# Attention's side products at other units, with VectorE's copies ahead of the row maximum

**Profiler page.** One profiled execution on the slowest core, in us unless ns is written; L12 is line 12 of the kernel. 1 busy time (PEld: TensorE's weight loads), 2 busy tenths in 40 slices (PEclk: granted clock), 3 DMA queues, 4 the chain that ended last, 5 costly groups with the idle time before them and its releaser, 6 DMA issues.

```text
span 117.8 us, 2669 instructions; the slowest of 8 cores (116.8 to 117.8 us)
## 1 busy us (share of the span) xinstructions
PE 105.3 (89%) x936; PEld 70.8 (60%) x940; DVE 88.4 (75%) x213; ACT 69.8 (59%) x216; POOL 48.1 (41%) x103
## 2 busy tenths in 40 slices
PE   5888959999899989999987997989988999889990
PEld 2246726476676655766545753766856699644980
DVE  0236749777678867999686759898799999678852
ACT  4014479689798877899797956243443206534830
POOL 0000063356665573779386700004797795000000
PEclk9999999999999999999999999999999999999999
DMA  2990999960000000000000000000000000000002
GB/s 42 212 230 17 176 291 338 317 243 8 0 3 6 0 0 0 8 0 0 0 8 0 0 6 0 0 0 0 0 0 8 0 0 0 0 0 0 0 6 89
DMA packets 1981, 5.91 MB, mean 50 GB/s; under 512 B 432, under 2 KB 1584, under 8 KB 1840
## 3 DMA queue, kind: packets, MB, share of 16 engines
q1 hardware_dynamic: 1680, 5.40, 15.5%
q10 hardware_dynamic: 288, 0.33, 1.8%
HBM read 5.47 MB, written 0.26 MB: 49 GB/s over the span
## 4 chain that ended last, share of the span: by engine, by line
PE 66%; DVE 18%; issue 5%; ACT 4%; DMA 4%; DVEq 0%; ACTq 0%
PE psum L695 13%; PE psum L735 11%; PE psum L715 9%; PE psum L143 6%; DVE neg_max L456 4%; DMA X<-x_dram 4%; PE psum L675 3%; PE psum L1376 3%; DVE s L1054 3%; PE psum L1266 2%; PE psum L241 2%; DVE xj L976 2%; DVE a L1043 2%; PE psum L665 2%; PE psum L1447 2%
## 5 line engine op out<-in xcount | busy, mean ns | idle before, releaser
L390 POOL TENSOR_SCALAR probs<-probs,recip 128x256 f32<-128x256 f32 x64 | 29.7, 485 | 24.5 <-DVE recip L462 24.5
L571 ACT ACTIVATE probs<-psum,neg_max 128x256 f32<-128x256 f32 x64 | 29.7, 478 | 2.4 <-DVE neg_max L456 2.3
L456 DVE TENSOR_REDUCE neg_max<-psum 128x4 f32<-128x1024 f32 x16 | 19.5, 1221 | 3.4 <-PE psum L695 3.2
L695 PE MATMUL psum<-cd,qq 64*128 64x256 f32 x128 | 18.0, 396 | 0.2 <-ACT qq L580 0.2
L735 PE MATMUL psum<-pT,z 128*64 128x256 f32 x128 | 17.2, 391 | 0.9 <-DVE pT L486 0.9
L143 PE MATMUL psum<-idle 128*128 128x512 bf16 x42 | 12.5, 436 | 2.8 <-ACT probs L571 1.2
L715 PEld LDWEIGHTS psum<-ident,probs 64*128 64x128 f32 x256 | 9.4, 138 | 7.6 <-issue 7.6
L950 POOL TENSOR_TENSOR rs<-r,s 128x256 f32<-128x256 f32 x15 | 11.5, 774 | 4.7 <-ACT r L1177 2.2
L735 PEld LDWEIGHTS psum<-pT,z 128*64 128x64 f32 x128 | 8.1, 136 | 8.9 <-issue 4.1
L571 ACT ACTIVATION_READ_ACCUMULATOR probs<-psum,neg_max 128x1 f32 x64 | 13.3, 208 | 0.0
L695 PEld LDWEIGHTS psum<-cd,qq 64*128 64x128 f32 x128 | 12.0, 186 | 1.8 <-ACT qq L580 0.6
(11 more groups left out here) (146 smaller groups left out, 164.3 us busy)
## 6 DMA issues: line engine op xcount, KB each, us to landing
params_sb<-params_dram SPq DMA_DIRECT2D x1, 3888.0 KB, 16.4
cd<-ctx_dram SPq DMA_DIRECT2D x2, 256.0 KB, 7.0
params_sb<-params_dram SPq DMA_DIRECT2D x1, 322.5 KB, 7.2
params_sb<-params_dram ACTq DMA_DIRECT2D x1, 260.0 KB, 5.4
X<-x_dram SPq DMA_DIRECT2D x1, 256.0 KB, 4.3
out_dram<-X SPq DMA_DIRECT2D x2, 128.0 KB, 1.8
params_sb<-params_dram ACTq DMA_DIRECT2D x1, 65.0 KB, 4.1
state_sb<-state_dram SPq DMA_DIRECT2D x1, 32.0 KB, 3.3
```

The lines of the kernel that those rows point to most:

```text
L390: nc.gpsimd.tensor_scalar(row, row, recip[:, s, n:n + 1], 1.0, ALU.mult, ALU.mult)\
L456: nc.vector.tensor_reduce(neg_max[:, g % 2, :], both_scores(g), mybir.AxisListType.X, ALU.max, negate=True)\
L571: nc.scalar.activation(probs[:, g % PROBS, h, q, :], scores(g, h)[:, q * C:(q + 1) * C], ACT.Exp, bias=neg_max[:, s, n:n + 1], accum_out=s ...
L695: ins = nc.tensor.matmul(scores(g, h)[:, q * C:(q + 1) * C], qq[HALF[h], m, v, q * P:(q + 1) * P], cd[HALF[h], m, :], start=True, stop=True)
```

**Timings so far.**

| | us |
|---|---|
| time, median of 3 (119.31 to 122.17) | 119.56 |
| the profiled execution: its own time | 119.56 |
| its span (slowest core) | 117.8 |
| TensorE busy in the span | 105.3 (89%) |
| VectorE busy | 88.4 (75%) |
| ScalarE busy | 69.8 (59%) |
| one row maximum (L456, VectorE) | 1.22 |
| one exponential (L571, ScalarE) and its read of the sum | 0.48 and 0.21 |
| one half of pT copied by VectorE (L486) / by ScalarE (L596) | 0.69 / 0.59 |
| one row of probabilities scaled by GpSimd (L390) | 0.49 |
| granted TensorE clock, mean of the slowest core | 1.0 |

**Reference program.**

```python
xn = groupnorm(input) * gamma + beta
q = einsum('oc,ncs->nos', Wq, xn) + bq
kv = einsum('od,nds->nos', Wkv, context) + bkv
att = softmax(einsum('nhqc,nhkc->nhqk', q * scale, k * scale))
y = einsum('nhqk,nhkc->nhqc', att, v)
x = input + einsum('co,nos->ncs', Wo, y) + bo
...
xa = ln(x, ln1_w, ln1_b)                      # RWKV time mixing
sx = shift(xa) - xa
t = tanh((xa + sx * maa_x) @ maa_w1)
...                                           # five mixes, scan over tokens, gate, second residual
```

**Change tried.** Seven parts. In the ramp, the third qq product precedes the first scores, both wz copies go to ScalarE and stand ahead of its first exponentials, the output bias is summed behind the second scores, and two groups of three filler matmuls (keep_clock) are gone. Side products move: z of sample 2 from unit 8 to 5, z of sample 3 from 12 to 9, qq 5 from 5 to 4, the layer norm's turn from 13 to 12. VectorE copies every qq and z ahead of the row maximum. The residuals of samples 0 and 1 are added whole in units 5 and 9. The first half of the layer norm follows one unit earlier. The low input's differences come one unit before its sums. At the end VectorE scales the last row of probabilities, and sample 2's residual follows the last pT copy.

```diff
 PAIR_SAMPLES = [slice(0, 2), slice(2, 4)]
 
 
-def low_inputs(nc, dve, shared, pair):
+def low_differences(nc, dve, shared, pair):
+
+    for c in range(CT):
+        shared.norm1.diff(nc, dve, c, PAIR_SAMPLES[pair], CT * pair)
+
+
+def low_sums(nc, dve, shared, pair):
 
     N1 = shared.norm1
     samples, done = PAIR_SAMPLES[pair], CT * pair
-    for c in range(CT):
-        N1.diff(nc, dve, c, samples, done)
     for c in range(CT):
         dve.wait_ge(N1.diff_done, done + c + 1)
         difference, _, token = N1.tokens_before(c, samples)
...
     first_added = sem("first_added")
     residual_added = sem("residual_added")
 
-    IN_SLOT = {1: ("z", 1), 3: ("qq", 4), 5: ("qq", 5), 6: ("qq", 6), 7: ("qq", 7), 8: ("z", 2), 12: ("z", 3),
-               13: ("ln", 0)}
-
-    RESIDUALS = {5: (0, 0), 6: (0, 1), 9: (1, 0), 10: (1, 1)}
-    TAKEN_FIRST = (5, 6, 12)
+    IN_SLOT = {1: ("z", 1), 3: ("qq", 4), 4: ("qq", 5), 5: ("z", 2), 6: ("qq", 6), 7: ("qq", 7), 9: ("z", 3),
+               12: ("ln", 0)}
+
+    RESIDUALS = {5: 0, 9: 1}
 
     def product_banks(kind, n):
-        if kind == "qq" and n in (1, 3):
+        if kind == "qq" and n in (1, 2, 3):
             return (banks[2], banks[3]) if n == 1 else (spare, banks[6])
         return turned
...
             pool.wait_ge(recip_ready, 2 * g + h + 1)
             for q in range(QT):
                 n = 2 * h + q
+                if g == UNITS - 1 and n == 2 * QT - 1:
+                    break
                 row = probs[:, g % PROBS, h, q, :]
                 nc.gpsimd.tensor_scalar(row, row, recip[:, s, n:n + 1], 1.0, ALU.mult, ALU.mult)\
                     .then_inc(norm_ready, 1)
...
 
         take("qq", 0)
         take("qq", 1)
+        take("qq", 2)
         row_max(0)
-        take("qq", 2)
-        dve.wait_ge(z_folded, 1)
-        nc.vector.tensor_copy(wz[:, :, 1, :], z_fold[1]).then_inc(wz_by_dve, 1)
+        row_max(1)
+        dve.wait_ge(bias_out_summed, 1)
         nc.vector.tensor_tensor(out_bias[:, :], par0("bo"), bias_out, ALU.add).then_inc(out_bias_ready, 1)
         invert_sums(0, 0)
-        row_max(1)
+        take("z", 0)
         invert_sums(0, 1)
-        dve.wait_ge(out_bias_ready, 1)
-        take("z", 0)
-        invert_sums(1, 0)
         take("qq", 3)
         for g in range(UNITS):
             m, v = divmod(g, HP)
             if g > 0:
                 take_pT(g - 1)
             if g in RESIDUALS:
-                add_residual(*RESIDUALS[g])
-            if g == UNITS // 2 + 3:
+                for part in range(2):
+                    add_residual(RESIDUALS[g], part)
+            if g == UNITS // 2 + 2:
 
                 dve.wait_ge(residual_added, 2)
                 norm1.moments(nc, dve, X, 0)
-            if g == UNITS // 2 + 4:
+            if g == UNITS // 2 + 3:
                 norm1.normalise(nc, dve, X, 0)
-            if g in IN_SLOT and g in TAKEN_FIRST:
+            if g in IN_SLOT and IN_SLOT[g][0] != "ln":
                 take(*IN_SLOT[g])
             if g + 2 < UNITS:
                 row_max(g + 2)
-            if g in IN_SLOT and g not in TAKEN_FIRST:
+            if g in IN_SLOT and IN_SLOT[g][0] == "ln":
                 take(*IN_SLOT[g])
             if g + 1 < UNITS:
                 if g == UNITS - 2:
-                    low_inputs(nc, dve, shared, 0)
-                for h in range(2) if g > 0 else (1,):
+                    low_sums(nc, dve, shared, 0)
+                for h in range(2):
                     invert_sums(g + 1, h)
-            if g == UNITS - 1:
-                for part in range(2):
-                    add_residual(B - 2, part)
+                if g == UNITS - 3:
+                    low_differences(nc, dve, shared, 0)
+        n = 2 * QT - 1
+        dve.wait_ge(recip_ready, 2 * UNITS)
+        last = probs[:, (UNITS - 1) % PROBS, 1, QT - 1, :]
+        nc.vector.tensor_scalar(last, last, recip[:, (UNITS - 1) % 2, n:n + 1], None, ALU.mult).then_inc(last_norm, 1)
         take_pT(UNITS - 1)
-        for part in range(2):
-            add_residual(B - 1, part)
+        for m in (B - 2, B - 1):
+            for part in range(2):
+                add_residual(m, part)
         dve.wait_ge(residual_added, B)
         norm1.moments(nc, dve, X, 1)
...
 
         take("qq", 0)
         take("qq", 1)
+        take("qq", 2)
+        act.wait_ge(z_folded, 1)
+        for h in range(2):
+            nc.scalar.copy(wz[:, :, h, :], z_fold[h]).then_inc(wz_ready, 1)
         exps(0, 0)
-        take("qq", 2)
         exps(0, 1)
-        act.wait_ge(z_folded, 1)
-        nc.scalar.copy(wz[:, :, 0, :], z_fold[0]).then_inc(wz_by_act, 1)
+        take("z", 0)
         exps(1, 0)
-        take("z", 0)
+        take("qq", 3)
         exps(1, 1)
-        take("qq", 3)
         for g in range(UNITS):
             m, v = divmod(g, HP)
             if g > 0:
...
                 take(*IN_SLOT[g])
             if 0 < g < UNITS - 1:
                 exps(g + 1, 1)
-            if m == B - 2 and v == 3:
+            if g == UNITS // 2 + 2:
                 norm1.inverse_std(nc, act, shared.eps, 0)
         act.preload_act_table(ACT.Tanh)
         take_pT(UNITS - 1)
...
             if g in IN_SLOT:
                 wait_taken(*IN_SLOT[g])
             for h in range(2):
-                pe.wait_ge(norm_ready, 4 * g + 2 * h + 2)
+                if g == UNITS - 1 and h == 1:
+                    pe.wait_ge(norm_ready, 4 * g + 2 * h + 1)
+                    pe.wait_ge(last_norm, 1)
+                else:
+                    pe.wait_ge(norm_ready, 4 * g + 2 * h + 2)
                 for k in range(QT):
                     for q in range(QT):
                         for r, rows in enumerate(HALF):
...
 
         product("qq", 0)
         product("qq", 1)
+        pe.wait_ge(qq_bias_ready, 2)
+        product("qq", 2)
         score(0)
-        wait_taken("qq", 0)
-        product("qq", 2)
         pe.wait_ge(loaded0[2], 16)
 
-        pe.wait_ge(qq_bias_ready, 2)
-        for v in range(HP):
-            for rows in HALF:
-                nc.tensor.matmul(bias_out[rows], wo[:, v, :], bv[:, v:v + 1], start=v == 0, stop=v == HP - 1,
-                                 skip_group_check=True)
+        wait_taken("qq", 2)
         for v in range(HP):
             for h, copy in HALF_PAIRS:
                 ins = nc.tensor.matmul(z_fold[h][HALF[copy], v, :], wv[HALF[h], v, :], wo[HALF[h], v, :],
...
         ins.then_inc(z_folded, 1)
         score(1)
 
-        pe.wait_ge(probs_ready, 4)
-        shared.keep_clock(nc, banks[1], 3)
-        pe.wait_ge(wz_by_act, 1)
-        pe.wait_ge(wz_by_dve, 1)
-        wait_taken("qq", 2)
+        pe.wait_ge(wz_ready, 2)
+        for v in range(HP):
+            for rows in HALF:
+                ins = nc.tensor.matmul(bias_out[rows], wo[:, v, :], bv[:, v:v + 1], start=v == 0, stop=v == HP - 1,
+                                       skip_group_check=True)
+        ins.then_inc(bias_out_summed, 1)
+        wait_taken("qq", 0)
         product("z", 0)
         pe.wait_ge(out_bias_ready, 1)
         product("qq", 3)
...
                 if g > 0:
                     attend(g - 1)
                 turn(g)
-            if g == 0:
-
-                pe.wait_ge(probs_ready, 8)
-                shared.keep_clock(nc, banks[2], 3)
         attend(UNITS - 1)
 
     return Layer(sync, gpsimd, vector, scalar, tensor)
...
         nc.vector.tensor_scalar(N1.xa[:, 0, PAIR_SAMPLES[1], 1:L + 1], by_sample(turn1[0][:, P:T]),
                                 vec["ln1_w"][:, 0:1], vec["ln1_b"][:, 0:1], ALU.mult, ALU.add)\
             .then_inc(N1.affine_done, 1)
-        low_inputs(nc, dve, shared, 1)
+        low_differences(nc, dve, shared, 1)
+        low_sums(nc, dve, shared, 1)
         mix_difference("v", 1, 0)
         for c in range(CT):
             mix_difference("k", c, 0)
```

More of the change, by code:

```diff
@@ L331, in attention @@
     qq_bias_ready = sem("qq_bias_ready")
-    wz_by_act = sem("wz_by_act")
-    wz_by_dve = sem("wz_by_dve")
+    wz_ready = sem("wz_ready")
+    bias_out_summed = sem("bias_out_summed")
     out_bias_ready = sem("out_bias_ready")
@@ L340, in attention @@
     norm_ready = sem("norm_ready")
+    last_norm = sem("last_norm")
     turned_ready = sem("turned_ready")
```

**Effect.** Faster: a run takes 1.2% less time than it did.

The changed kernel took 118.06 us (median of 4 runs, 117.40 to 118.24) against 119.45 us before. Its ratio to the kernel before is 0.988, 95% interval 0.984 to 0.993: 1.4 us less. The spans tell of more: the median core went from 117.25 to 115.1 us, 2.2 us less. So there are two questions: which parts gave the 2.2 us, and what took 0.8 us of them back.

A forecast was written before the change was run, and what follows sets the result against it. TensorE was taken to bound attention from about 18 to 69 us, with a ScalarE chain in the ramp before it; 1.4 + 0.9 + 0.2 - 0.1 + 0.1 = 2.5 us off 119.56 gave 117.1 us, range 116.2 to 118.5.

The forecast's parts named there:

- The sum for the work: Whole kernel: 1.4 + 0.9 + 0.2 - 0.1 + 0.1 = 2.5 us gained, from 119.56 to 117.1 us.
- the ramp: Before the first unit: z starts near 14.7, third scores near 16.2, fourth near 18.8, leaving about 1.4 us of gain.
- the 16 units and the end: Product units gain 0.9 and 0.2 us, lose 0.1 us to a late transposed copy; the end gains 0.1 us at most.
- the fillers stood in idle time: Ramp: the fillers that go were in the idle time ahead of z and the fourth scores.
- the thinner ramp would keep TensorE's clock: Ramp: the idle time left without the fillers is estimated too short to cost clock.
- The copies ahead of the maximum: Product units: transposes' waits for a qq copy, 0.9 us, and for z, 0.2 us, go when the copy precedes the maximum.
- the split low input: At the end: with the last row scaled by VectorE, shortens work TensorE's low product hides; 0.1 us at most.
- the last row that VectorE scales: At the end: with the split low input, shortens work TensorE's low product hides; 0.1 us at most.
- The strongest way to the other side: Units: maximum 0.5 to 1.1 us later delays transposes, seven units lose 0.4 us each, ramp gives nothing: 121.5 us.

**Why the prediction was right in direction and a microsecond low.**

The forecast was 117.1 us, 2.5 us less than before; 118.06 us came, inside the range of 116.2 to 118.5 us. The main cause of the gain is the shorter ramp ahead of the first unit, 1.6 of the 2.2 us by which the median core's span shrank. The sum for the work (2.5 us against 2.2 us of span) was near partly by luck: the ramp was put too low, the 16 units and the end too high (1.1 us against 0.55 us). And 0.8 us that the time lost against the span was not in it.

- **Main cause of the gain: the ramp.** Forecast was 1.4 us, by taking two copies out from among ScalarE's first exponentials and dropping two filler groups. With the old ramp put back into the changed kernel the median core's span is 116.7 us against 115.1: 1.6 us of the 2.2 us. Taking only the fillers out of the kernel before shortened the span by 0.8 us, so half of the ramp's gain is fillers that stood on the chain; the other half goes by subtraction to the order, which no run tried with the fillers kept. That the fillers stood in idle time, as I had put it, was wrong: in the kernel before, two matmuls of the first group held the first z product from 16.07 to 16.66 us, and the second group ran in front of the fourth scores for 0.75 us. That the thinner ramp would keep TensorE's clock held: the granted clock stayed at 1.0 there, the full 2.4 GHz.

- **The copies ahead of the maximum.** The forecast took 1.1 us from the old waits of the transposes for VectorE's copies of qq and z, and those waits did disappear. Yet the units and the end together, that is the changed kernel with the old ramp against the kernel before, gave only 0.55 us of span. With all seven copies put behind the maximum, at their new units, the span grew by 2.7 us and the kernel took 121.0 us; the transposes then waited 3.0 us for copies, where the kernel before had 1.1 us of such waits. That is no measure of what the change did to the order, as the kernel before already had three of the seven copies ahead of the maximum. It does show that at the new units, with a whole residual in front of two of the z copies, the order is needed more than before. What the moves of products and residuals cost or gave by themselves no run shows; the split low input, next, accounts for 0.45 us of what is missing.

- **The step that failed in the units: the split low input.** I had it, together with the last row that VectorE scales, as hidden work, 0.1 us of gain at most. The low input's differences, put one unit before its sums, stand on VectorE ahead of the transposed copy of unit 13; that copy starts 0.45 us behind ScalarE's half, and the attention product waits 1.31 us instead of 0.88. Put back beside the sums, the differences let the span fall to 114.6 us and the time to 117.2 us. In the last two units no scores are left to cover such a delay, and the 0.43 us of longer wait is paid in full. The last row's part was not tried alone.

- **The step that was missing: the code packet.** The sum took each microsecond off the span for one off the time. Before, the time stood 1.74 to 1.84 us above the slowest core's span; after, 1.8 to 2.5 us, and the longest span stood further above the median core (0.8 us, against 0.35). Dropping the six fillers shortened TensorE's instruction stream enough that the eighth packet of code, which before moved at 111 to 113 us on every core, was no longer inside the span on any; the trace shows it on one core, at 116.7 us in a span of 114.8 us, and not at all on the other seven. Without the fillers the kernel before had a span 0.8 us shorter and the old time (ratio 1.000, 0.998 to 1.003). Nine short matmuls in the ramp's idle time brought the packet back to 109 to 111 us: with the same span of 115.1 us the changed kernel then took 117.5 us. That is 0.5 us of the 0.8 us that went missing.

- **How far the packet explains the loss.** It is shown in part: the time above the longest span went back to 1.74 to 1.84 us in every run, but the ratios to the kernel before, 0.988 and 0.982, have intervals that overlap. And with the low input's differences put back beside its sums the kernel took 117.2 us with the packet still late: its time lay 2.6 us above the median core's span, against 2.95 us in the changed kernel and 2.4 us with the nine short matmuls. So the late packet alone need not cost as much as 0.5 us. The rest is the slowest core's span above the median's. In two of the changed kernel's four runs one core had 116.4 us, 1.4 us above the median, and these two runs took 118.2 us. Where a trace was kept of such a core, in two kernels with short matmuls behind TensorE's last one, the code packet moved while the output was being written, and the write took 2.8 to 3.0 us instead of 1.3 to 1.4. Whether that happened in those two runs stays open, as no trace of them was kept.

- **The strongest way to the other side**, a late maximum that reaches the transposes through GpSimd, for 121.5 us, did not come (seven units at 0.4 us each on top of 119.56 us make 122.4 us, so the 121.5 us did not follow from its terms): GpSimd still waited 22.0 us for reciprocals, and the transposes waited for it once, in the ramp. What a late maximum does reach, a little, is VectorE's own transposed copy: behind unit 9, a z unit, VectorE began that copy at 47.83 us, ScalarE at 47.52.

The Trainium skill, page "Runtime: NRT & Kernel Launch", section "Instruction fetch mechanics", states that code is streamed in blocks of 16 KiB (256 instructions) while the engine executes, and that crossing a block's end is "mostly hidden". The profile agrees on the size: 8 packets carry 0.13 MB, 16 KB each. It also agrees on "mostly": where the eighth packet moved at 109 to 113 us the time stayed 1.8 us above the longest span. A packet that moved during the output's write, however, went with 1.5 us more for that write.

**What to carry to other kernels.**

Compare the change of the span with the change of the time: where the span shrinks and the time does not, count the code packets in the profile and see when the last one moves, and whether that is while the output is written. Filler matmuls behind a wait on the chain are not free, and should be priced by the chain and not by the idle time around them. Before work is moved one unit earlier on a shared engine, look at what stands right behind its new place: here an elementwise pair of 0.6 us delayed by 0.45 us a copy that the chain waited for.

**What the hardware showed that I had not expected.**

- A kernel with 12 fewer matmul and weight load instructions and a span 0.8 us shorter took the same time (119.4 us).
- The cost goes with when the last 16 KB of TensorE's code moves. At 109 to 113 us, ended before the output's write begins, nothing shows. In the kernels whose profiled run has it behind the span, or not in the trace, the time stood up to 2.9 us above the slowest span instead of 1.8. It did not in every run of theirs: in two of the changed kernel's four it was 1.8 us, with one core 1.4 us long instead, and where the packet moved in those runs is not known.
- Where the packet moved during the write of the output, that write took 2.8 to 3.0 us instead of 1.3 to 1.4, on all three cores of 72 where they met and on no other. These cores had spans 1.2 to 1.9 us above the median core's. A core whose packet ended 0.12 us before its output began had no such delay.
